# Eight expert tiles, scheduled from the counts of two query groups, interleaved with the routing of the last group

## The chip, the core and the metric

The kernel runs on one core of one Trainium2 chip. The metric is device time in microseconds. The kernel before takes 699.1 us, the median of three runs (698.22 to 701.25). TensorE multiplies matrices, VectorE (DVE) and ScalarE (ACT) work on SBUF and PSUM, GpSimd (POOL) does slower elementwise work and indirect DMAs, and SyncE (SP) only issues DMAs and waits on semaphores.

## The reference: one gated cross-attention block with a mixture of experts

The tensor x has 2048 tokens of width 256, the context 1601 keys. First comes attention, then a mixture of eight experts of which each token uses two; both are added to x through a tanh gate.

```python
x = x + tanh(g_xattn[0]) * xattn(layernorm(x), ctx_1024, mask, Wq, Wk, Wv, Wo)   # 16 heads of 64
x = x + tanh(g_ffn[0]) * ffn(layernorm(x), Wg, W1, W2, W3)

# ffn
gate_out = einsum('bsd,ed->bse', x, Wg)              # 8 experts
top_v, top_i = top_k(gate_out, 2)
probs = softmax(top_v)
for e in range(8):
    w_e = sum(probs * (top_i == e), axis=-1)
    h1 = einsum('bsd,hd->bsh', x, W1[e])             # 256 -> 512
    h2 = einsum('bsd,hd->bsh', x, W2[e])
    g = h1 * sigmoid(h1) * h2
    out = out + einsum('bsh,dh->bsd', g, W3[e]) * w_e[..., None]
```

All numbers are float32. The mask of the inputs leaves keys only among the last 401 of the context. The kernel tests this on the device and then takes a fast path that computes those keys alone; the profile is of this path.

## The kernel before, in words

The 2048 tokens are 16 tiles of 128, in four query groups of four tiles. Attention walks over 32 chunks (four groups times eight pairs of heads) of four steps each, so 128 "duos" (one token tile, two heads), as one software pipeline: `fast_attention` of each engine is a loop over the step n up to STEPS_FAST = 144, in which different duos stand at different places. In step n TensorE computes scores of duo n (L1134) and, of earlier chunks, the product with the values (L1159) and the output projection (L1169); VectorE masks and takes the maximum (L868), ScalarE exponentiates (L584), GpSimd scales (L471), VectorE transposes 32x32 blocks (L880), and SyncE and ScalarE regroup the blocks by DMA (`regroup`, L295). VectorE adds the projection to x (`residual`, L887). The tensors are handed on by semaphores; every engine executes its instructions in order.

Routing of a query group r is a function `routing(r, s)` on each engine, in stages s = 0 to 25: statistics and normalised rows on VectorE (L817, L838), transposes, logits and counts on TensorE (L1097, L1104, L1113 to L1115), choice of two experts on VectorE, softmax on ScalarE, and at the end an indirect DMA of GpSimd that scatters each token's row, with its weight and its number, into the region of its expert in `x_regrouped` in DRAM (L459). `taken` counts how far each region is filled. Group r is routed in the steps from ROUTE0 + 32 r = 47 + 32 r on, one stage a step, so groups 0, 1 and 2 beside attention; group 3 after the loop.

Then all engines meet in `attention_done`. VectorE computes a schedule from the counts of all groups (L980 to L1011): for each of the 39 possible tiles of 128 rows the expert and the first row. SyncE issues the weights of five experts (`load_expert`, L260 to L262) right behind the barrier, then zero rows that fill each region to a full tile (`write_pads`, half on SyncE, half on ScalarE), then the first four tiles (`load_tile`, L355), the stores of x, and the other three experts. GpSimd raises `experts_ready` for each expert that is in:

```python
            for e in range(NE):
                pool.wait_ge(expert_in[e], 48)
                pool.nop().then_inc(experts_ready, 1)
            pool.wait_ge(stored, 5 * 16)
```

TensorE waits for that in front of an expert's first product:

```python
            def first_hidden(s, buf, expert):
                ...
                pe.wait_ge(experts_ready, expert + 1)
```

An expert tile is pipelined over the engines: TensorE transposes its rows (L1308), multiplies by W1 and W2 (`hidden`, L1313), ScalarE applies silu and VectorE the gate (`gate`, L1018), TensorE transposes (L1332) and projects down (L1339), VectorE scales by the token's weight (L1030), and GpSimd adds the rows to the output by an indirect DMA (`add_tile`, L518). Four buffers hold tiles (RING = 4). 36 tiles run.

Of the kernel before, what the change touches and what calls it, by code (L numbers as in the profile page):

```python
# [53 lines left out]
EARLY = 5  # L54
RING = 4
# [6 lines left out]
STEPS_FAST = DUOS + 16  # L62
# [7 lines left out]
def build(nc, x, ctxT, mask, g_xattn, g_ffn, Wq, Wk, Wv, Wo, WgT, W1T, W2T, W3T, out):  # L70
    with ExitStack() as ctx:
# [10 lines left out]
        xnT = sb("xnT", [P, KT, S], F32)  # L82
# [38 lines left out]

        with ExitStack() as attn:
            wq_sb = sb("wq_sb", [P, KT, H * HD], F32, attn)
            wo_sb = sb("wo_sb", [P, HP, D], F32, attn)
            qT = sb("qT", [P, 2, GQ], F32, attn)

            with ExitStack() as fast:
                biases = sb("biases", [P, NT, LASTK], BF16, fast)
                kT = sb("kT", [P, HP, LASTK], F32, fast)
                v_sb = sb("v_sb", [P, NS, H, HD], F32, fast)  # L130
                ctx_last = sb("ctx_last", [P, KT, LASTP], F32, fast)
# [31 lines left out]
        with ExitStack() as ffn:  # L163
            w1_sb = sb("w1_sb", [P, KT, NE, FH], F32, ffn)
            w2_sb = sb("w2_sb", [P, KT, NE, FH], F32, ffn)
            w3_sb = sb("w3_sb", [P, HT, NE, D], F32, ffn)
            total = sb("total", [P, NE], F32, ffn)
            tiles = sb("tiles", [P, 4, NE], F32, ffn)
            has_tile = sb("has_tile", [P, NE, NT], F32, ffn)
            sched_f = sb("sched_f", [1, 2, NSCHED, NE], F32, ffn)  # L170
            leap = sb("leap", [1, NE], F32, ffn)
            sched_s = sb("sched_s", [1, 2, NSCHED], F32, ffn)
            n_tiles = sb("n_tiles", [1, 1], I32, ffn)
            sched = sb("sched", [1, 2, NSCHED], I32, ffn)
            pad_row = sb("pad_row", [1, NE], I32, ffn)
            xg = sb("xg", [P, RING, XW], F32, ffn)
            ids = sb("ids", [P, RING], I32, ffn)
            xgT = sb("xgT", [P, 2, KT, P], F32, ffn)
# [85 lines left out]
        def tiles_there(eng):  # L264
            eng.wait_ge(sched_ready, 2)
            return eng.value_load(n_tiles[0:1, 0:1], min_val=FULL, max_val=NG)
# [116 lines left out]
        def _(pool):  # L383
# [137 lines left out]
            for k in range(RING):  # L521
                add_tile(0, k)
# [885 lines left out]
```

## Time and profile before

| | |
|---|---|
| median of three runs | 699.1 us (698.22 to 701.25) |
| the profiled execution | 698.08 us |
| its span | 696.3 us |
| mean granted clock of TensorE | 0.961 of full speed |
| busy: TensorE | 628.6 us (90%) |
| busy: VectorE | 389.6 us (56%) |
| busy: GpSimd | 309.1 us (44%) |
| busy: ScalarE | 285.3 us (41%) |

The profiled execution is one run on its own: 1.8 us of its 698.08 lie outside the span, and it is 1.0 us under the median. The page also cuts the span into 40 slices of 17.4 us; a digit is the busy share of an engine in tenths, PEclk the clock that was granted to TensorE.

```profile
PE   4599999999999999999999994419999999999995
DVE  3676988888978879887799753221122222222221
```

A digit 9 is 90% or more. Slices 25 to 27 (about 418 to 470 us) are where TensorE's row drops to 4, 4 and 1: left of them stands attention, right of them the expert tiles. VectorE's row falls from mostly 7 to 9 in attention to 1 and 2 in the expert tiles. Read the rows below by their place in this picture.

### The profile page before, as it was taken

The numbers are of one execution on the slowest core, as the hardware profiler recorded it, in microseconds if no ns is written. First come the engines' busy times: TensorE is split into PE (matmuls) and PEld (weight loads), VectorE is DVE, ScalarE is ACT, GpSimd is POOL, SyncE is SP. The second block draws the span as 40 slices with busy tenths as digits, with TensorE's granted clock in tenths as the row PEclk, the third lists the DMA queues.
The fourth block names the chain that finished last, engine by engine and source line by source line (L and its number), as shares of the span: only waits on it lengthen the run. The fifth ranks groups of instructions, "written<-read, shape, count | busy, mean of one in ns | idle before, by whom it ended". The sixth has DMA issues, their size and how long they took to land.

```text
span 696.3 us, 10945 instructions
## 1 busy us (share of the span) xinstructions
PE 628.6 (90%) x2958; PEld 349.6 (50%) x2959; DVE 389.6 (56%) x1161; ACT 285.3 (41%) x742; POOL 309.1 (44%) x272
## 2 busy tenths in 40 slices
PE   4599999999999999999999994419999999999995
PEld 2344455454555444555545542405566666666663
DVE  3676988888978879887799753221122222222221
ACT  2456755565555555645465520102222222222221
POOL 2344655555555885646856452240233222222221
PEclk9899999999999999999999999558999999999998
DMA  8805776768674867565877683969332222222222
GB/s 278 297 1 121 172 162 142 173 140 176 141 155 107 189 167 177 125 155 129 204 153 173 124 194 110 373 192 353 90 60 45 45 45 45 45 44 46 45 45 35
DMA packets 92643, 95.25 MB, mean 137 GB/s; under 512 B 11056, under 2 KB 86704, under 8 KB 92592
## 3 DMA queue, kind: packets, MB, share of 16 engines
q1 hardware_dynamic: 69872, 71.54, 40.6%
q10 hardware_dynamic: 15936, 14.17, 8.9%
q0 software_dynamic: 6784, 8.95, 8.0%
q8 instruction: 22, 0.36, 0.2%
q14 instruction: 29, 0.24, 0.1%
HBM read 27.72 MB, written 12.36 MB: 58 GB/s over the span
## 4 chain that ended last, share of the span: by engine, by line
PE 69%; POOL 7%; SPq 6%; DMA 6%; DVE 5%; issue 4%; ACT 1%; ACTq 0%; POOLq 0%; DVEq 0%
PE ps_s L1313 14%; PE ps_s L1134 13%; PE ps_o L1159 13%; PE ps_o L1339 7%; PE ps_a L1169 7%; PE ps_a L1066 7%; POOL x_regrouped L459 3%; POOL probs L471 3%; DMA out_dram<-yg,ids 2%; PE ps_o L1145 2%; DMA wg_sb<-WgT_dram 2%; PE ps_t L1332 2%; DVE blocksT L880 2%; PE ps_a L1104 1%; DMA xg<-x_regrouped 1%
## 5 line engine op out<-in xcount | busy, mean ns | idle before, releaser
L471 POOL TENSOR_TENSOR probs<-probs,inv_sum 128x802 f32<-128x802 f32 x128 | 194.8, 1523 | 154.2 <-DVE inv_sum L859 153.4
L584 ACT ACTIVATE probs<-probs,neg_max 128x401 f32<-128x401 f32 x256 | 159.2, 624 | 146.8 <-DVE neg_max L868 146.7
L868 DVE CUSTOM_DVE_ANT_0 probs<-ps_s,biases 128x401 f32<-128x401 f32 x256 | 136.9, 572 | 52.6 <-PE ps_s L1134 52.1
L1313 PE MATMUL ps_s<-w_sb,xgT 128*128 x296 | 141.9, 603 | 1.4 <-ACT xgT L684 1.4
L880 DVE STREAM_TRANSPOSE blocksT<-probs 128x832 f32<-128x832 f32 x128 | 133.1, 1040 | 9.0 <-POOL probs L471 9.0
L518 POOL DMA_INDIRECT out_dram<-yg,ids x36 | 55.9, 1552 | 171.7 <-DVE yg L1030 128.3
L1159 PE MATMUL ps_o<-probsT,v_sb 128*64 128x512 f32 x512 | 123.8, 606 | 3.5 <-DMA probsT<-blocksT 3.5
L1134 PE MATMUL ps_s<-kT,qT 64*128 64x201 f32 (+1 forms) x1024 | 121.9, 357 | 1.4 <-DMA wg_sb<-WgT_dram 1.4
L1134 PEld LDWEIGHTS ps_s<-kT,qT 64*128 64x128 f32 x1024 | 82.8, 187 | 78.9 <-DVE neg_max L868 42.2
L1018 DVE TENSOR_TENSOR gated<-ps_s,silu 128x512 f32<-128x512 f32 x37 | 25.6, 692 | 136.3 <-PE ps_s L1313 136.3
L1313 PEld LDWEIGHTS ps_s<-w_sb,xgT 128*128 128x128 f32 x296 | 54.1, 194 | 41.6 <-issue 39.9
L697 ACT COPY gatedT<-ps_t 128x512 f32<-128x512 f32 x36 | 21.1, 586 | 125.9 <-PE ps_t L1332 125.9
L1169 PE MATMUL ps_a<-wo_sb,oT 128*128 128x256 f32 x256 | 64.9, 397 | 4.6 <-ACT qT L541 2.6
L1339 PE MATMUL ps_o<-w_sb,gatedT 128*128 x288 | 68.2, 379 | 0.0
L1066 PE MATMUL ps_a<-xnT,wq_sb 128*128 128x512 f32 x128 | 63.1, 616 | 0.8 <-ACT xnT L545 0.8
L1159 PEld LDWEIGHTS ps_o<-probsT,v_sb 128*64 128x64 f32 x512 | 31.5, 137 | 57.2 <-issue 52.7
L1169 PEld LDWEIGHTS ps_a<-wo_sb,oT 128*128 128x128 f32 x256 | 46.6, 192 | 18.7 <-ACT qT L541 9.2
L1339 PEld LDWEIGHTS ps_o<-w_sb,gatedT 128*128 128x128 f32 x288 | 51.9, 190 | 5.6
L584 ACT ACTIVATION_READ_ACCUMULATOR probs<-probs,neg_max 128x1 f32 x256 | 47.8, 187 | 0.0
L1030 DVE TENSOR_SCALAR yg<-ps_o,xg 128x256 f32<-128x256 f32 x36 | 17.4, 484 | 48.1 <-PE ps_o L1339 39.5
L684 ACT COPY xgT<-ps_t 128x256 f32<-128x256 f32 x38 | 14.1, 372 | 53.3 <-PE ps_t L1308 53.3
L459 POOL DMA_INDIRECT x_regrouped<-rows,place x32 | 31.6, 988 | 9.7 <-issue 8.0
(127 smaller groups left out, 421.9 us busy)
## 6 DMA issues: line engine op xcount, KB each, us to landing
probsT<-blocksT SPq DMA_DIRECT2D x288, 96.0 KB
probsT<-blocksT SPq DMA_DIRECT2D x96, 128.0 KB
probsT<-blocksT ACTq DMA_DIRECT2D x96, 96.0 KB
xg<-x_regrouped SPq DMA_DIRECT2D x39, 129.0 KB, 2.1
probsT<-blocksT ACTq DMA_DIRECT2D x32, 128.0 KB
w_sb<-W1T_dram SPq DMA_DIRECT2D x8, 512.0 KB, 8.3
w_sb<-W2T_dram SPq DMA_DIRECT2D x8, 512.0 KB, 8.6
w_sb<-W3T_dram SPq DMA_DIRECT2D x8, 512.0 KB, 10.7
```

The costliest lines, as they stand in the source:

```text
L459: pool.indirect_dma_start(out=x_regrouped, out_offset=bass.IndirectOffsetOnAxis(ap=place[:, c, t:t + 1], axis=0), in_=rows[:, c, t, :], in ...
L471: pool.tensor_tensor(duo, duo, inv_sum[:, u:u + 2].unsqueeze(2).to_broadcast([P, 2, LASTK]), ALU.mult)\
L518: pool.indirect_dma_start(out=out, out_offset=bass.IndirectOffsetOnAxis(ap=ids[:, k % RING:k % RING + 1], axis=0), in_=yg[:, k % 2, :], in ...
L584: act.activation(probs[:, b, 0:LASTK], probs[:, b, 0:LASTK], ACT.Exp, bias=neg_max[:, b:b + 1], scale=-1.0, accum_out=sum_exp[:, b:b + 1]) ...
L868: dve.tensor_tensor_reduce(probs[:, b, 0:LASTK], ps_s[u % 4][:, 0:LASTK], biases[:, tile, :], HD ** -0.5, 3e38, ALU.add, ALU.min, neg_max[ ...
L880: dve.transpose(blocksT[:, c % 2, :, :, t * 32:(t + 1) * 32].rearrange("p c u n -> p u c n"), probs[:, u:u + 2, :].rearrange("p u (c n) -> ...
L1066: mm = pe.matmul(ps_a[:, :], wq_sb[:, k, p * P:(p + 1) * P], xnT[:, k, i * GQ:(i + 1) * GQ], start=(k == 0), stop=(k == KT - 1))
L1134: mm = pe.matmul(ps_s[(2 * d + odd) % 4][:, k0:k1], qT[h0:h0 + HD, c % 2, t * P:(t + 1) * P], kT[h0:h0 + HD, c % HP, k0:k1], start=True, s ...
L1159: mm = pe.matmul(ps_o[odd * HD:(odd + 1) * HD, :], v_sb[:, s, 2 * (c % HP) + odd, :], probsT[:, c % 2, s, :, odd, :], start=(s == 0), stop ...
L1169: mm = pe.matmul(ps_a[:, n * D:(n + 1) * D], oT[:, c % 4, t * P:(t + 1) * P], wo_sb[:, c % HP, :], start=(c == 2 * g), stop=(c == 2 * g + 1))
L1313: mm = pe.matmul(bank[:, :], xgT[:, buf, k, :], w[:, k, bass.ds(expert, 1), :].squeeze(1), start=(k == 0), stop=(k == KT - 1))
L1339: mm = pe.matmul(ps_o[:, 0:D], gatedT[:, k, :], w3_sb[:, k, bass.ds(expert, 1), :].squeeze(1), start=(k == 0), stop=(k == HT - 1))
```

## The change

Eight expert tiles are run before the rest, and group 3 is routed beside them.

- A first schedule is computed from the counts of groups 0 and 1, on VectorE, in five pieces behind the routing stages of steps 106 to 110. It names the first eight tiles that are already full. `schedule(later, ops)` holds both schedules, 21 operations and two that write the table; the second is computed in the old place of the first, behind group 3's routing, from all counts less the eight tiles.
- The stages of group 3's routing are dealt out to the first eight tiles by the table BESIDE, on every engine: stages 0 to 7 stand ahead of tile 0, 8 to 10 ahead of tile 1, and so on.
- The barrier `attention_done` is gone from the fast path. SyncE issues expert 0 when the last scores are masked, waits until the last regrouped blocks have landed and loads eight tiles (RING = 8), then experts 1 to 3, then 4 to 7. The weights lie by expert in one tensor `w_sb`, in memory that attention used.
- `experts_ready` is now raised by SyncE, behind all of these issues, and no longer by GpSimd.
- The pads are all written by SyncE; x is stored in four pieces, three of them in attention (chunks 13, 21 and 29).
- The last two output projections use banks of their own and go at step 138, and TensorE waits for two weights (`wo_in`, `wg_in`) where it uses them, not at the start of attention.

SyncE in the place behind the last attention transfer, before (`L260` to `L262` are `load_expert`, `L257` the pads, `L355` `load_tile`):

```order
L260 DMA w1_sb<-W1T_dram 128x2x512 [waits attention_done]
L261 DMA w2_sb<-W2T_dram 128x2x512
L262 DMA w3_sb<-W3T_dram 128x4x256
...
L344 DMA x_regrouped<-pads 128x258 [waits pads_made]
L256 TENSOR_LOAD pad_row [waits pad_rows_ready,pads_made]
L256 ISA x2
L257 ISA
L257 DMA x_regrouped<-pads 128x258
...
L269 TENSOR_LOAD sched [waits sched_ready,scattered,padded]
...
L355 DMA xg<-x_regrouped 128x258
```

And of the change (`L269` is `load_expert`, `L344` `load_tile`; the rows from `L394` on stand behind the last weights and carry the wait for all eight experts):

```order
L269 DMA w_sb<-W1T_dram 128x2x512 [waits masked_ready]
L269 DMA w_sb<-W2T_dram 128x2x512
L269 DMA w_sb<-W3T_dram 128x4x256
L277 TENSOR_LOAD sched [waits sched_ready,scattered,probsT1_in,probsT0_in]
...
L344 DMA xg<-x_regrouped 128x258
...
L269 DMA w_sb<-W1T_dram 128x2x512
L269 DMA w_sb<-W2T_dram 128x2x512
L269 DMA w_sb<-W3T_dram 128x4x256
...
L269 DMA w_sb<-W1T_dram 128x2x512 [waits pv_ready]
...
L394 DMA out_dram<-pads 128x256 [waits expert0_in,expert1_in,expert2_in,expert3_in,expert4_in,expert5_in,expert6_in,expert7_in,pads_made]
L336 DMA out_dram<-xs 128x4x256 [waits group_added]
...
L264 TENSOR_LOAD pad_row [waits pad_rows_ready,pads_made]
```

Expert 0 and the tile loads have moved ahead of the other weights, and the pads behind them; `x_regrouped<-pads` and the signals of `experts_ready` come after the twenty-fourth weight transfer.

VectorE at the first gate, before (`L1018` is `gate`, `L1026` and `L1030` scale a tile's output):

```order
L1010 TENSOR_SCALAR sched<-sched_s 1x39 [waits route]
L1011 TENSOR_SCALAR sched<-sched_s 1x39
L1018 TENSOR_TENSOR gated<-ps_s1,silu 128x512 [waits h2_ps,silu_ready]
L1018 TENSOR_TENSOR gated<-ps_s1,silu 128x512 [waits gatedT_ps,h2_ps,silu_ready]
L1026 CAST ids<-xg 128x1 [waits xg0_in]
L1030 TENSOR_SCALAR yg<-ps_o,xg 128x256 [waits y_ps]
```

And of the change (`L1074` is `gate`; `L847` to `L868` are routing stages of group 3, up to its normalised rows):

```order
L1074 TENSOR_TENSOR gated<-ps_s1,silu 128x512 [waits h2_ps,silu_ready]
L847 BN_STATS r_halves<-xs 128x6 [waits group_added]
L847 BN_STATS r_halves<-xs 128x6 x3
L853 BN_AGGR r_mean_var<-r_halves 128x2 [waits stats_taken]
L853 BN_AGGR r_mean_var<-r_halves 128x2 x3
L757 TENSOR_SCALAR var<-r_mean_var 128x4 [waits stats_ready]
...
L868 TENSOR_SCALAR rows<-xs,r_mean_var,var 128x256 [waits scattered,newton]
L868 TENSOR_SCALAR rows<-xs,r_mean_var,var 128x256 x3
L1074 TENSOR_TENSOR gated<-ps_s1,silu 128x512 [waits gatedT_ps,h2_ps,silu_ready]
L1082 CAST ids<-xg 128x1 [waits xg0_in]
L1086 TENSOR_SCALAR yg<-ps_o,xg 128x256 [waits y_ps]
```

The statistics of group 3 now stand between the gate of tile 0 and the gate of tile 1.

VectorE at step 106 of attention, before (`L880` transposes blocks, `L859` and `L868` belong to the next duos):

```order
L880 STREAM_TRANSPOSE blocksT<-probs 128x2x13x32 [waits scaled,probsT0_in]
L859 RECIPROCAL inv_sum<-sum_exp 128x2 [waits probs_ready]
L887 SCALAR_TENSOR_TENSOR xs<-ps_a,tanh_g,xs 128x512 [waits wo_ps]
L868 ISA probs,neg_max<-ps_s2,biases 128x401 [waits blocks_ready,scores_ready]
L868 ISA neg_max 128x1
```

And of the change (`L974`, `L953` and `L962` are the same operations; `L897` to `L909` are the first five of `schedule`):

```order
L974 STREAM_TRANSPOSE blocksT<-probs 128x2x13x32 [waits scaled,probsT0_in]
L897 TENSOR_SCALAR base<-number 1x8 [waits routed]
L899 TENSOR_TENSOR total<-taken,base 1x8 [waits route]
L901 SCALAR_TENSOR_TENSOR has_tile<-total,fill 1x128 [waits route]
L906 TENSOR_REDUCE in_all<-has_tile 1x8 [waits route]
L909 COPY sums<-in_all 1x8 [waits route]
L953 RECIPROCAL inv_sum<-sum_exp 128x2 [waits probs_ready]
L981 SCALAR_TENSOR_TENSOR xs<-ps_a,tanh_g,xs 128x512 [waits wo_ps]
L962 ISA probs,neg_max<-ps_s2,biases 128x401 [waits blocks_ready,scores_ready]
L962 ISA neg_max 128x1
```

Each operation of the schedule waits for the one ahead of it (`route`), and the mask of the next duo stands behind five of them.

The diff, cut to its core (constants, SyncE, GpSimd, ScalarE, VectorE, TensorE):

```diff
-EARLY = 5
-RING = 4
+RING = 8
+N1 = RING
...
-STEPS_FAST = DUOS + 16
+BESIDE = ((0, 1, 2, 3, 4, 5, 6, 7), (8, 9, 10), (12, 13, 14, 15, 16), (17, 18, 19, 20, 21, 22, 23), (24, 25), (), (), ())
+SCHED_STEP = 106
+LAST_WO = DUOS + 10
+STEPS_FAST = DUOS + 12
...
+        def wo_bank(g, half):
+            return ps_s[2 + half] if g == CHUNKS // 2 - 1 else ps_a
+
+        def half_bank(r, half):
+
+            return ps_s[2] if isinstance(r, int) and r == NR - 1 and half == 1 else ps_a
+
...
+                    if c in (13, 21, 29):
+                        store(c // 8 - 1)
+                sp.wait_ge(masked_ready, 2 * DUOS)
+                load_expert(sp, 0)
                 for slot in range(2):
                     sp.wait_ge(probsT_in[slot], 16 * REGROUP * CHUNKS // 2)
-                sp.nop().then_inc(attention_done, 1)
+                sp.wait_ge(sched_ready, 2)
+                sp.wait_ge(scattered, 16 * 2 * GT * 2)
+                for k in range(N1):
+                    load_tile(0, k)
+                for e in range(1, 4):
+                    load_expert(sp, e)
+                sp.wait_ge(pv_ready, CHUNKS)
+                for e in range(4, NE):
+                    load_expert(sp, e)
...
+            for e in range(NE):
+                sp.wait_ge(expert_in[e], 48)
+                sp.nop().then_inc(experts_ready, 1)
             sp.wait_ge(pads_made, 2)
+            sp.dma_start(out[S:, :], pads[:, 0:D]).then_inc(stored[NR], 16)
+            store(NR - 1)
             sp.dma_start(x_regrouped[NOWHERE:, :], pads[:, :]).then_inc(padded, 16)
-            write_pads(sp, 0, NE // 2)
+            write_pads(sp, 0, NE)
             sp.wait_ge(padded, 16 * (NE + 1))
             sp.wait_ge(scattered, 16 * 2 * NT)
-            sp.wait_ge(sched_ready, 2)
-
...
-            for e in range(NE):
-                pool.wait_ge(expert_in[e], 48)
-                pool.nop().then_inc(experts_ready, 1)
-            pool.wait_ge(stored, 5 * 16)
...
+            for n in range(NR - 1):
+                pool.wait_ge(stored[n], 16)
+            for k in range(N1):
+                for s in BESIDE[k]:
+                    routing(NR - 1, s)
                 add_tile(0, k)
+            for n in (NR - 1, NR):
+                pool.wait_ge(stored[n], 16)
             with pool.Fori(1, FULL // RING) as i:
...
-            write_pads(act, NE // 2, NE)
...
+            def schedule(later, ops):
...
+                if SCHED_OPS - 1 in ops:
+                    dve.wait_ge(route, SCHED_OPS * (2 if later else 1))
+                    dve.tensor_scalar(sched[:, 1, s0:s1], experts_of, float(NE - 1), None, ALU.min).then_inc(sched_ready, 1)
+                    dve.tensor_scalar(sched[:, 0, s0:s1], rows_of, float(NOWHERE), None, ALU.min).then_inc(sched_ready, 1)
+                    if later:
+                        dve.sem_inc(pad_rows_ready, 1)
...
+                    if n == LAST_WO + 1:
+                        residual(CHUNKS // 2 - 1, 1)
...
+                    if SCHED_STEP <= n < SCHED_STEP + 5:
+                        if n == SCHED_STEP:
+                            dve.wait_ge(routed, 2)
+                        schedule(False, range(5 * (n - SCHED_STEP), min(5 * (n - SCHED_STEP) + 5, SCHED_OPS)))
-                for s in range(LAST_STAGE + 1):
-                    routing(NR - 1, s)
...
-            dve.wait_ge(attention_done, ENGINES)
...
             gate(0)
-            for k in range(RING):
+            for k in range(N1):
+                for s in BESIDE[k]:
+                    routing(NR - 1, s)
+                if k == 4:
+                    dve.wait_ge(routed, NR)
+                    schedule(True, range(SCHED_OPS))
...
             def fast_attention():
                 pe.wait_ge(k_ready, HP)
                 pe.wait_ge(wv_in, 16)
-                pe.wait_ge(wo_in, 16)
-                pe.wait_ge(wg_in, 16)
...
+                        if n == 18:
+                            pe.wait_ge(wo_in, 16)
+                        if n == LAST_WO:
+                            pe.wait_ge(masked_ready, 2 * DUOS)
                         out_projection((n - 18) // 8, (n - 18) // 4 % 2)
+                        if n == LAST_WO:
+                            out_projection((n - 18) // 8, 1)
...
-            with pe.Fori(0, FULL // RING) as i:
+            for k in range(N1):
+                for s in BESIDE[k]:
+                    routing(NR - 1, s)
+                if k == N1 - 1:
+                    pe.wait_ge(sched_ready, 4)
+                ffn_tile(0, k)
```

## Rows read from the trace of the kernel before

**Rows 1.** TensorE in order of time: start us, us, what ran [idle before <-releaser].
```profile
32.91 1.71 PE L1134 MATMUL ps_s<-kT,qT 64*128 64x201 f32 x8 [1.45 <-DMA wg_sb<-WgT_dram]
...
354.09 1.99 PE L1169 MATMUL ps_a<-wo_sb,oT 128*128 128x256 f32 x8 [1.26 <-ACT qT L541]
...
380.96 0.66 PE L1097 MATMUL ps_a<-ident,rows 128*128 128x128 f32 x4
...
393.22 1.95 PE L1104 MATMUL ps_a<-wg_sb,rowsT 128*128 128x8 f32 x16
...
407.19 1.04 PE L1115 MATMUL ps_a<-both,ones 128*128 128x32 f32 x8
...
421.15 3.65 PE L1159 MATMUL ps_o<-probsT,v_sb 128*64 128x512 f32 x16 [3.48 <-DMA probsT<-blocksT]
...
428.38 1.99 PE L1169 MATMUL ps_a<-wo_sb,oT 128*128 128x256 f32 x8 [0.84 <-DVE xs L887]
...
467.53 0.66 PE L1308 MATMUL ps_t<-ident,xg 128*128 128x128 f32 x2 [18.16 <-DMA xg<-x_regrouped]
...
468.84 6.29 PE L1313 MATMUL ps_s<-w_sb,xgT 128*128 x8 [0.66 <-ACT xgT L684]
476.08 1.98 PE L1313 MATMUL ps_s<-w_sb,xgT 128*128 x4 [0.73 <-ACT xgT L684]
...
493.50 0.44 PE L1308 MATMUL ps_t<-ident,xg 128*128 128x128 f32 x2 [1.65 <-DMA xg<-x_regrouped]
```

**Rows 2.** The chain that ended last, in order of time: start us, us, link.
```profile
517.24 1.73 PE ps_o L1339 x8
...
523.06 1.73 PE ps_o L1339 x8
```

**Rows 3.** SyncE's DMA issues in order of time (same columns).
```profile
414.67 3.19 SPq L295 DMA_DIRECT2D probsT<-blocksT  x5
...
431.35 0.40 SPq L260 DMA_DIRECT2D w_sb<-W1T_dram  x1
...
437.12 1.46 SPq L260 DMA_DIRECT2D w_sb<-W1T_dram  x1
...
444.89 1.14 SPq L262 DMA_DIRECT2D w_sb<-W3T_dram  x1
...
454.61 4.12 SPq L257 DMA_DIRECT2D x_regrouped<-pads  x4
...
465.35 3.66 SPq L355 DMA_DIRECT2D xg<-x_regrouped  x4
```

**Rows 4.** Windows: us, busy (count) PE PEld DVE ACT POOL, PEclk, DMA share, GB/s.
```profile
435.00:440.00 5.00, 2.20 (x8) 1.43 (x8) 1.72 (x7) 0.70 (x2) 1.42 (x3) 0.50 1.06 380
...
433.00:434.00 1.00, 0.00 (x0) 0.00 (x0) 0.86 (x8) 0.00 (x0) 0.00 (x0) 0.56 0.69 270
...
474.00:475.00 1.00, 1.00 (x4) 0.37 (x3) 0.00 (x0) 0.00 (x0) 0.00 (x0) 0.96 1.04 347
```

**Rows 5.** VectorE in order of time (columns as in rows 1).
```profile
431.41 1.40 DVE L817 BATCH_NORM_STATS2 r_halves<-xs 128x6 f32<-128x256 f32 x4 [0.24 <-DVEq L892]
...
435.45 1.38 DVE L838 TENSOR_SCALAR rows<-xs,r_mean_var,var 128x256 f32<-128x256 f32 x4
...
453.57 0.16 DVE L980 CAST pad_row<-taken 1x8 int32<-1x8 f32 x1 [5.83 <-issue]
...
458.57 0.35 DVE L1011 TENSOR_SCALAR sched<-sched_s 1x39 int32<-1x39 f32 x1
...
475.23 0.69 DVE L1018 TENSOR_TENSOR gated<-ps_s,silu 128x512 f32<-128x512 f32 x1 [16.31 <-PE ps_s L1313]
```

**Rows 6.** VectorE's waits, 346 to 376: total us, count, mean.
```profile
DVE probs L868 <- PE ps_s L1134: 0.6, 2, 0.3
```

**Rows 7.** DMA issues: count, KB each, median us from issue to landing.
```profile
w_sb<-W3T_dram SPq DMA_DIRECT2D x8, 512.0 KB, 10.7
...
x_regrouped<-pads ACTq DMA_DIRECT2D x4, 129.0 KB, 3.2
```

More of the change, by code:

```diff
@@ L210, in build @@
         attention_done = sem("attention_done")
-        stored = sem("stored")
+        stored = [sem(f"stored{n}") for n in range(NR + 1)]
         carried = sem("carried")
@@ L316, in _, with store, load_tile @@
             sp.dma_start(wg_sb[:, :, :], WgT.rearrange("(k p) e -> p k e", p=P)).then_inc(wg_in, 16)
+            def store(g):
+                sp.wait_ge(group_added, g + 1)
+                sp.dma_start(out[g * GQ:(g + 1) * GQ, :].rearrange("(t p) d -> p t d", p=P),
+                             xs[:, GT * g:GT * g + GT, :]).then_inc(stored[g], 16)
+            def load_tile(i, k):
+                s = RING * i + k
+                if not first(s, RING):
+                    sp.wait_ge(y_ready, s - RING + 2)
+                row = table(sp, 0, s, NOWHERE)
+                sp.dma_start(xg[:, k % RING, :], x_regrouped[bass.ds(row, P), :]).then_inc(xg_in[k % RING], 16)
             with sp.If(last_block_only(sp)):
@@ L962, in full_attention @@
                 dve.nop().then_inc(attention_done, 1)
-                with dve.Fori(0, NR) as r:
+                with dve.Fori(0, NR - 1) as r:
                     for s in range(LAST_STAGE + 1):
                         routing(r, s)
+                dve.wait_ge(routed, NR - 1)
+                schedule(False, range(SCHED_OPS))
             with dve.Else():
                 full_attention()
-            dve.wait_ge(attention_done, ENGINES)
-            steps = [0]
-            def step(ins):
-                steps[0] += 1
-                ins.then_inc(route, 1)
-                dve.wait_ge(route, steps[0])
@@ L1309, in transpose_x, with hidden @@
                 mm.then_inc(xgT_ps, 1)
-            def hidden(s, buf, expert, w, bank, done):
+            def hidden(s, buf, expert, n, bank, done):
                 for k in range(KT):
-                    mm = pe.matmul(bank[:, :], xgT[:, buf, k, :], w[:, k, bass.ds(expert, 1), :].squeeze(1), start=(k == 0), stop=(k == KT - 1))
+                    mm = pe.matmul(bank[:, :], xgT[:, buf, k, :],
+                                   w_sb[:, bass.ds(expert, 1), (n * KT + k) * FH:(n * KT + k + 1) * FH].squeeze(1),
+                                   start=(k == 0), stop=(k == KT - 1))
                 mm.then_inc(done, 1)
@@ L1325, in second_hidden @@
                     pe.wait_ge(gated_ready, s)
[L1326 removed]
+                hidden(s, buf, expert, 1, ps_s[1], h2_ps)
             def transpose_gated(s):
@@ L1362, in ffn_tile @@
                 project_down(s, now)
-            with pe.Fori(0, FULL // RING) as i:
+            for k in range(N1):
+                for s in BESIDE[k]:
+                    routing(NR - 1, s)
+                if k == N1 - 1:
+                    pe.wait_ge(sched_ready, 4)
+                ffn_tile(0, k)
+            with pe.Fori(1, FULL // RING) as i:
                 for k in range(RING):
```

225 lines of the change are left out of this document (116 added, 109 removed).

## Prediction

> **What bounds the kernel now.** I read the profile in five steps. First the timeline of TensorE, which nearly never idles, except in one place: its last attention matmul starts at 428.38 and takes 1.99, and then, but for small routing matmuls, nothing runs until the first token tile is transposed at 467.53; the first expert matmul is at 468.84 [rows 1]. Behind that place the chain of waits is TensorE alone, one tile every 523.06 - 517.24 = 5.82 us [rows 2]. So 38 us between attention and experts are what this change can win, and whatever it puts into the tile period or into a TensorE-bound attention step is paid in full. Third, SyncE's timeline: it starts to issue expert weights at 431.35 and is held up by the queue. The first issue takes 0.40, but from the tenth (437.12) to the end of the fifteenth (444.89 + 1.14 = 446.03) two experts take 8.9 us [rows 3], while the transfers run at 380 GB/s [rows 4], about 4.1 us for the 1.57 MB of an expert. SyncE executes in order, so anything behind these issues waits. Fourth, VectorE: the last group's statistics begin at 431.41, normalised rows are ready at 435.45 + 1.38 = 436.8, the schedule is computed from 453.57 to 458.57 + 0.35 = 458.9, and the first gate is done at 475.23 + 0.69 = 475.9 [rows 5]. Fifth, VectorE's waits and the DMA landings, used below.
>
> **When the first expert matmul can start.** It no longer needs the last group: eight full tiles come from the counts of two groups. It needs tile 0, expert 0, and the count of loaded experts, and that count is now given by SyncE, behind its own issues of all 24 weight transfers. So:
> - In the old run SyncE's last attention transfer is issued by 414.67 + 3.19 = 417.9 [rows 3]; the last landed by 421.1, where TensorE's wait for it ends [rows 1].
> - Attention ends later. The first schedule adds 23 small VectorE instructions in steps 106 to 110. The 23 of the old schedule (453.57 to 458.9, 5.3 us) are the nearest rows [rows 5]; five of them had 312 elements and have 64 or 8 now, and some waits fall beside other work, so I take 4.5. These steps lie where VectorE is already late: TensorE waits 1.26 us at 354.09 for a copy that follows VectorE [rows 1], and VectorE itself waits for TensorE's scores only 0.6 us in 346 to 376 [rows 6]. So 4.5 - 0.6 = 3.9 reaches TensorE (bounds 0, if the stall were ScalarE's own, and 5.3). At the start TensorE no longer waits for two weights that it does not use yet; that wait was 1.45 us [rows 1], of which I credit 0.5, since VectorE still waits for one of them. The net is +3.4. The three stores now put between attention transfers cost nothing as long as SyncE's wait before each chunk covers them; without that cover, an issue each, about 1 us.
> - SyncE then issues expert 0 (hidden: the landing wait lasts to 421.1 + 3.4 = 424.5), eight tile loads at 3.66 / 4 = 0.92 each [rows 3], until 431.8, and 21 weight transfers: 14.7 us for the first fifteen as before (431.35 to 446.03) and 8.9 for six more. That is 455.4, and 455.5 with the signal. Bounds: 440.3, if every issue took 0.40, and 465.0, if SyncE were free only when the last weights, issued at 454.3, have landed 10.7 later [rows 7]. I take 455.5, because the old run shows the same mix on the same queue.
>
> So expert work starts 468.84 - 455.5 = 13.3 us earlier, not 38. TensorE idles about 22 us before it and starts at the lower clock, as it did before. The last group's routing does not use that gap either: VectorE's first gate stands ahead of it and waits for the first expert matmuls.
>
> The Trainium skill, "DMA: Bandwidth & Descriptors", section "Issuing engines are not separate DMA queues", says that the sequencer's time to start a DMA is usually small beside the DMA. By that rule the 21 issues would be over at about 440. The trace does not agree here: issues of the same 512 KB take 1.1 to 1.5 us once the queue is full [rows 3].
>
> **From the first expert matmul to tile 8.** Count from that matmul (time 0). In the old run the eighth tile's down projection starts at 523.06 - 468.84 = 54.2 [rows 1, 2], with one 1.65 us wait for a tile's rows at 493.50 [rows 1], which goes: all eight tiles are in SBUF.
> - TensorE gets the routing matmuls: two groups of transposes, 0.66 each, sixteen matmuls for the logits, 1.95, ten for the counts at 1.04 / 8 each, 1.3 [rows 1]. Together 4.6, in full.
> - The routing's other work lies beside tiles. Gate 0 is done at 475.9 - 468.84 = 7.1, the normalised rows 5.4 later at 12.5 [rows 5]; TensorE ends tile 0 at about 13.2 and does not wait. The expert choice and the table switches fall into tiles 2 and 3, behind 5.8 us each. The scatters share GpSimd with the adds of finished tiles; two output buffers cover them.
> - Tiles 1 to 3 end at 13.2 + 3 x 5.8 + 4.6 = 35.2. VectorE scales tile 3's output (35.9) and computes the second schedule (23 instructions, taken as 5.6): 41.5. Its gate of tile 5 stands behind that and is done at 42.2; TensorE needs it one projection into tile 5, at 35.2 + 5.8 + 1.7 = 42.7, so it is covered, barely. SyncE writes eight pad blocks alone, where SyncE and ScalarE wrote four each: 0.9 to start, 8 x 4.12 / 4 = 8.2 [rows 3], to 50.6; landing 3.2 [rows 7]: 53.8; the load of tile 8, 2.2 from its issue to the transpose (465.35 to 467.53) and 0.7 to read the table: 56.7.
> - TensorE wants tile 8 inside tile 6, at 35.2 + 2 x 5.82 + 3.9 = 50.7. It stands still for 6.0 (bounds 3 and 9, with pad writes at 0.8 or at 1.46 each; the latter is the slow weight issue of rows 3).
> - The clock: after the last attention matmul (430.4) it went from full, 2.4 GHz, to half, 1.2 GHz, inside 433 to 434, and came back at the start of 474 to 475 [rows 4], though in the 3.48 us wait at 421.15 the matmuls kept their pace [rows 1]. A wait of 6.0 should lose it. Eight expert matmuls took 6.29 at the lower clock against 2 x 1.98 at the higher [rows 1]: 2.3 lost (bounds 0 and 3.5).
>
> Sum behind the start: 4.6 - 1.65 + 6.0 + 2.3 = +11.2. From tile 8 on the period is TensorE's 5.82 again, and the tail is the old one.
>
> **Sum.** -13.3 + 11.2 = -2.1. The profiled execution of before took 698.1 us (the median of the runs is 699.1), so 696.0. A difference under 0.5%, 3.5 us, cannot be told from no change here.
>
> **Rivals.**
> 1. *The queue gives SyncE back only when the last weights have landed*, and the first tile starts at 465.0. For it: that issues wait at all, with landings of 10.7 us. Against: fifteen issues of 7.9 MB were over 14.7 us after the first began, when 380 GB/s had moved 5.6 MB at most. Price: 468.84 - 465.0 = 3.8 won, 11.2 lost: 705.5, slower. The break-even is a first tile at 457.6; from 461.1 on it is measurably slower.
> 2. *VectorE's added work is absorbed and the tile-8 wait does not take the clock.* For it: ScalarE stands between VectorE and TensorE at 354.09. Against: rows 6, VectorE hardly waits. Price: 3.9 and 2.3 less, 689.8.
> 3. *Issues stay short*: each weight issue takes 0.40 and the start is at 440.3, 15.2 earlier than forecast: 680.8. For it the first issue in rows 3, against it the tenth and the fifteenth. This is what the rule of the Trainium skill above would give.
> 4. *The change does what it says*, the tiles begin right behind attention at about 434 (430.4 + 3.4) and the whole routing lies beside them: 468.84 - 434 = 34.8 won, 4.6 - 1.65 = 3.0 lost, 666. Against: the signal that an expert is in stands behind every weight issue, and VectorE's gate 0 ahead of the routing.
>
> **How the numbers follow.** Forecast 0.62 with its own range 690 to 700 (start 453 to 458, tile-8 wait 3 to 9, clock 0 to 3.5); rival 1 0.14; rival 2 0.12; rival 3 0.09; rival 4 0.03. About 0.40 of the forecast's 0.62 lies within 3.5 us of before (its centre is 2.1 below), 0.19 lower, 0.03 higher. With rivals 2, 3 and 4 faster that is 0.43; rival 1 puts 0.12 in slower and 0.02 in same, as its start may lie between 457.6 and 461.1, and I move 0.04 more from same to slower for waits among the handoffs that I set at nothing: same 0.38, slower 0.19. The range leaves out rivals 3 and 4 and the far end of rival 1: 686 to 703.
>
> **What would show it.** Right: SyncE's weight issues solid to about 455 and TensorE's first expert matmul directly behind their end; VectorE's statistics of the last group after its first gate; one TensorE wait of about 6 us for tile 8's rows, with the lower clock behind it; waits of about 5 us in all, in place of the 1.26, near step 110. Wrong: a first expert matmul before 445 or after 460, a tile-8 wait under 3 or over 9, or waits over 2 us at a routing handoff.

## The result, and the profile after

The changed kernel takes 701.64 us (median of 20 runs, 697.98 to 704.92), the one before 699.17 (20 runs, 696.72 to 702.39). The ratio is 1.0032, with a 95% interval of 1.0017 to 1.0047: 2.2 us slower. The forecast was 696.0 and faster; the time lies inside the range, on the wrong side of no change. The profiled execution of after took 703.82, 2.2 above its median, with a span of 702.1, which is 5.8 longer than the span of before. The steps below add up to these 5.8; by the medians some 3 of them are spread between executions.

TensorE in order of time in the kernel after (columns as in rows 1; `L1374` is the product with W1 or W2, `L1369` transposes a tile's rows, `L1402` projects down, `L1219` and `L1229` are the attention's last two products):

```profile
350.20 0.95 PE L1194 MATMUL ps_s<-kT,qT 64*128 64x201 f32 x8 [0.79 <-DVE neg_max L962]
...
357.14 2.89 PE L1229 MATMUL ps_a<-wo_sb,oT 128*128 128x256 f32 x8 [3.19 <-ACT qT L573]
359.96 1.69 PE L1194 MATMUL ps_s<-kT,qT 64*128 64x201 f32 x8
...
426.47 5.27 PE L1219 MATMUL ps_o<-probsT,v_sb 128*64 128x512 f32 x16 [5.36 <-DMA probsT<-blocksT]
...
461.24 6.70 PE L1374 MATMUL ps_s<-w_sb,xgT 128*128 x8 [23.98 <-SPq L392]
...
507.75 1.99 PE L1402 MATMUL ps_o<-w_sb,gatedT 128*128 x8 [1.52 <-issue]
510.68 1.98 PE L1374 MATMUL ps_s<-w_sb,xgT 128*128 x4 [0.95 <-ACT xgT L710]
...
520.11 0.69 PE L1369 MATMUL ps_t<-ident,xg 128*128 128x128 f32 x2 [5.29 <-DMA xg<-x_regrouped]
520.59 3.62 PE L1402 MATMUL ps_o<-w_sb,gatedT 128*128 x8
524.01 2.55 PE L1374 MATMUL ps_s<-w_sb,xgT 128*128 x4
...
528.77 1.89 PE L1402 MATMUL ps_o<-w_sb,gatedT 128*128 x8
```

The first expert matmul starts at 461.24, where it was 468.84 [rows 1]: 7.6 won. Its wait of 24 us is put down to `L392`, SyncE's signal. The eighth tile's down projection is 528.77 - 461.24 = 67.5 behind it, where it was 54.2 [rows 1, 2]: 13.3 lost. The net is 5.7 of the 5.8.

SyncE's issues in the kernel after (start, us, what, count):

```profile
427.30 9.33 SPq L344 DMA_DIRECT2D xg<-x_regrouped  x8
436.67 0.43 SPq L269 DMA_DIRECT2D w_sb<-W1T_dram  x1
...
442.90 1.27 SPq L269 DMA_DIRECT2D w_sb<-W3T_dram  x1
...
459.71 0.81 SPq L269 DMA_DIRECT2D w_sb<-W3T_dram  x1
...
503.23 11.41 SPq L265 DMA_DIRECT2D x_regrouped<-pads  x8
518.08 8.17 SPq L344 DMA_DIRECT2D xg<-x_regrouped  x7
```

Weight issues run from 436.67 to 460.52 without a gap, and the first matmul follows 0.7 behind their end. The pads take 11.41, and tile 8 is loaded 3.4 behind them.

VectorE in the kernel after (columns as in rows 5):

```profile
468.06 0.69 DVE L1074 TENSOR_TENSOR gated<-ps_s,silu 128x512 f32<-128x512 f32 x1 [31.05 <-PE ps_s L1374]
468.67 1.39 DVE L847 BATCH_NORM_STATS2 r_halves<-xs 128x6 f32<-128x256 f32 x4
...
496.76 0.21 DVE L897 TENSOR_SCALAR base<-number 1x8 f32<-1x8 f32 x1
...
502.22 0.16 DVE L945 TENSOR_SCALAR sched<-sched_s 1x31 int32<-1x31 f32 x1
```

The last group's statistics follow the first gate, and the second schedule is done at 502.4, 41.1 behind the first expert matmul (41.5 was forecast). The windows of after (columns as in rows 4) show the clock behind the waits:

```profile
426.00:427.00 1.00, 0.53 (x2) 0.29 (x4) 0.00 (x0) 0.00 (x0) 0.86 (x1) 0.68 0.63 185
...
519.00:520.00 1.00, 0.00 (x0) 0.00 (x0) 0.00 (x0) 0.00 (x0) 0.00 (x0) 0.50 0.48 132
525.00:526.00 1.00, 1.00 (x4) 0.42 (x3) 0.00 (x0) 0.00 (x0) 0.99 (x1) 0.83 0.49 130
```

In the wait for tile 8 the granted clock is down to 0.50 (1.2 GHz), and it comes back in 525 to 526.

### The profile page after: what moved, and what is told of

Same layout as the page of the kernel before. It is cut to its first block, busy times and chain, and to the rows that moved or that the text cites. A ratio compares the mean times of both kernels' runs of the same rounds, so it can differ in the third digit from the quotient of the medians.

```text
span 702.1 us, 10838 instructions
## 1 busy us (share of the span) xinstructions
PE 628.4 (90%) x2958; PEld 348.4 (50%) x2959; DVE 392.7 (56%) x1187; ACT 287.9 (41%) x744; POOL 309.9 (44%) x272
## 4 chain that ended last, share of the span: by engine, by line
PE 66%; issue 9%; SPq 7%; DMA 6%; POOL 6%; DVE 4%; ACT 2%; ACTq 0%; POOLq 0%; DVEq 0%
PE ps_s L1194 13%; PE ps_s L1374 12%; PE ps_o L1219 12%; PE ps_a L1127 7%; PE ps_o L1402 7%; PE ps_a L1229 6%; SPq L269 3%; POOL probs L505 3%; POOL x_regrouped L493 2%; DMA out_dram<-yg,ids 2%; PE ps_o L1205 2%; PE ps_s L1121 2%; DVE blocksT L974 2%; PE ps_t L1395 2%; DMA w_sb<-W3T_dram 2%
## 5 line engine op out<-in xcount | busy, mean ns | idle before, releaser
L962 DVE CUSTOM_DVE_ANT_0 probs<-ps_s,biases 128x401 f32<-128x401 f32 x256 | 136.8, 572 | 52.9 <-PE ps_s L1194 51.0
L1374 PE MATMUL ps_s<-w_sb,xgT 128*128 x296 | 143.2, 608 | 25.8 <-SPq L392 24.0
L974 DVE STREAM_TRANSPOSE blocksT<-probs 128x832 f32<-128x832 f32 x128 | 133.2, 1041 | 9.1 <-POOL probs L505 9.1
L1219 PE MATMUL ps_o<-probsT,v_sb 128*64 128x512 f32 x512 | 124.9, 611 | 5.7 <-DMA probsT<-blocksT 5.7
L1074 DVE TENSOR_TENSOR gated<-ps_s,silu 128x512 f32<-128x512 f32 x37 | 25.6, 691 | 150.4 <-PE ps_s L1374 137.8
L1374 PEld LDWEIGHTS ps_s<-w_sb,xgT 128*128 128x128 f32 x296 | 54.4, 196 | 66.4 <-issue 64.7
L1402 PE MATMUL ps_o<-w_sb,gatedT 128*128 x288 | 69.9, 387 | 1.5 <-issue 1.5
L1229 PE MATMUL ps_a<-wo_sb,oT 128*128 128x256 f32 x240 | 60.7, 396 | 4.9 <-ACT qT L573 4.6
L1219 PEld LDWEIGHTS ps_o<-probsT,v_sb 128*64 128x64 f32 x512 | 31.7, 137 | 60.3 <-issue 53.8
L1402 PEld LDWEIGHTS ps_o<-w_sb,gatedT 128*128 128x128 f32 x288 | 53.0, 194 | 7.7 <-issue 1.8
L1229 PEld LDWEIGHTS ps_a<-wo_sb,oT 128*128 128x128 f32 x240 | 43.6, 191 | 17.4 <-ACT qT L573 11.2
L1127 PEld LDWEIGHTS ps_a<-xnT,wq_sb 128*128 128x128 f32 x128 | 21.8, 189 | 24.0 <-issue 24.0
## 6 DMA issues: line engine op xcount, KB each, us to landing
w_sb<-W1T_dram SPq DMA_DIRECT2D x8, 512.0 KB, 10.3
```

The lines of the kernel that those rows point to most:

```text
L962: dve.tensor_tensor_reduce(probs[:, b, 0:LASTK], ps_s[u % 4][:, 0:LASTK], biases[:, tile, :], HD ** -0.5, 3e38, ALU.add, ALU.min, neg_max[ ...
L974: dve.transpose(blocksT[:, c % 2, :, :, t * 32:(t + 1) * 32].rearrange("p c u n -> p u c n"), probs[:, u:u + 2, :].rearrange("p u (c n) -> ...
L1127: mm = pe.matmul(ps_a[:, :], wq_sb[:, k, p * P:(p + 1) * P], xnT[:, k, i * GQ:(i + 1) * GQ], start=(k == 0), stop=(k == KT - 1))
L1219: mm = pe.matmul(ps_o[odd * HD:(odd + 1) * HD, :], v_sb[:, s, 2 * (c % HP) + odd, :], probsT[:, c % 2, s, :, odd, :], start=(s == 0), stop ...
L1229: mm = pe.matmul(wo_bank(g, half)[:, n * D:(n + 1) * D], oT[:, c % 4, t * P:(t + 1) * P], wo_sb[:, c % HP, :], start=(c == 2 * g), stop=(c ...
L1374: mm = pe.matmul(bank[:, :], xgT[:, buf, k, :], w_sb[:, bass.ds(expert, 1), (n * KT + k) * FH:(n * KT + k + 1) * FH].squeeze(1), start=(k ...
```

## The experiments

Theory: two waits on SyncE's order decide. The count of loaded experts stands behind all weight issues, and tile 8 behind eight pad writes. Rivals: the queue itself holds SyncE; the new VectorE work was free; the routing behind the first gate costs.

**The count between the issues.** SyncE raises the count inside its issue loop:

```diff
-                for e in range(1, 4):
-                    load_expert(sp, e)
+                load_expert(sp, 1)
+                signal(0)
+                for e in range(2, NE):
...
+                    load_expert(sp, e)
+                    if e >= 3:
+                        signal(e - 2)
```

> One part undone: SyncE raises the count of loaded experts between its weight issues (expert 0's behind the issue of expert 1, each later one two experts behind), instead of behind all 24 transfers. Theory (the start of the experts is set by SyncE's own order of issue): the first expert matmul moves from 461.2 to 440 to 441, since the issues of expert 1 end at 439.4 and the signal takes 0.7; TensorE's idle 24.0 us before it shrinks to about 3; all that stands behind moves along, so the time is 701.6 - 21 = about 681 (677 to 686). Rival (the queue holds SyncE until what it has issued has landed, 10 us): the first matmul not before 447, the time 687 or more. Second rival (the routing of the last group and the load of tile 8 do not move with the start): the wait for tile 8 grows by what the start wins, and the time falls by less than 5.

Measured: 680.12, ratio to before 0.9714 (0.9681 to 0.9746). TensorE:

```profile
438.65 5.39 PE L1381 MATMUL ps_s<-w_sb,xgT 128*128 x8 [2.40 <-SPq L348]
...
497.61 0.69 PE L1376 MATMUL ps_t<-ident,xg 128*128 128x128 f32 x2 [9.38 <-DMA xg<-x_regrouped]
```

The start moved by 22.6 us and the time by 21.5. Of the 24 us TensorE keeps 2.4, while SyncE issues expert 1; the rest was SyncE's program order: expert 0 and tile 0 lay in SBUF (tile 0's rows are transposed at 435.85). The rival that the queue gives SyncE back only with the landing falls, as does the second. The wait for tile 8 is larger, 9.38, since the waits of 1.52 and 0.95 ahead of it are not there (0.16 is left), but tile 8 comes 59.0 behind the first expert matmul, as in after (58.9): it goes along with the start.

**The first schedule behind attention.** Two operations must stay, since the routing of the next group changes `taken`:

```diff
-                    if SCHED_STEP <= n < SCHED_STEP + 5:
+                    if n == SCHED_STEP:
                         ...
+                        schedule(False, range(2))
+                    if n == DUOS + 2:
+                        schedule(False, range(2, SCHED_OPS))
```

> One part moved: of the first schedule's 23 VectorE instructions two stay in step 106 and 21 go behind VectorE's last block transpose (step 130), where it idles 12 us. Theory (the 23 instructions in steps 106 to 110 reach TensorE nearly in full): the 4.4 us by which TensorE runs behind the old kernel from 361 on become about 0.4, its last wait for a regrouped block ends at about 422.5 instead of 426.5, the first expert matmul is at 457, the time 701.6 - 4 = 697.6 (696 to 699.5). Rival (the stores of x between SyncE's attention transfers, or noise of one execution, make attention late): the delay stays over 3 and the time at 701 to 702. Second rival: the schedule is now late for the tile loads, and the start moves by less than 2.

Measured: 697.53, ratio 0.9953 (0.9930 to 0.9976). The time is as expected, but the trace is not:

```profile
355.58 3.67 PE L1230 MATMUL ps_a<-wo_sb,oT 128*128 128x256 f32 x8 [1.81 <-ACT qT L573]
...
458.73 3.79 PE L1375 MATMUL ps_s<-w_sb,xgT 128*128 x5 [22.66 <-SPq L392]
```

(The second row ends with its view, after five of the eight matmuls.) With two operations left the wait is 1.81, 0.55 over the 1.26 of before; with 23 it is 3.19, and 0.79 before it, 2.7 over. That part of the theory holds in every profile: 3.19 in all eight with 23 operations, 1.81 or 1.82 in all five with two. But here the eight matmuls behind the 1.81 take 3.67 where they took 1.99 [rows 1]: the clock was at 0.50 in 356 to 359. So the start moved by 2.5 only, and not by 4. The rest of the shorter execution stands behind the start, where the edit changes nothing: the eight pads took 10.34 instead of 11.41 and the wait for tile 8 was 3.67. Of the 4 us I count the 2.1 of the waits as shown.

**Pads on two queues.**

```diff
-            write_pads(sp, 0, NE)
+            write_pads(sp, 0, NE // 2)
...
+                if k == 5:
+                    write_pads(act, NE // 2, NE)
```

> One part undone: of the eight pad blocks SyncE writes four and ScalarE four, as before; ScalarE's four stand ahead of its copy for tile 5. Theory (the wait for tile 8 is SyncE's eight pad writes, 11.4 us): they end at about 509 instead of 514.6, tile 8's rows are there when TensorE wants them at 514.8, the wait of 5.3 and the slow matmuls behind it (2.7) go, and ScalarE's four issues, about 1 us each, put 2 to 4 us on TensorE at tile 5: 701.6 - 8 + 3 = 696.6 (693.5 to 698.5). Rival (the scatters of the last group, issued until 507.4, or a slow read of x_regrouped set the wait): the wait stays over 3 us, and the time is 701 or more.

Measured: 695.93, ratio 0.9937 (0.9914 to 0.9960). TensorE:

```profile
507.56 1.99 PE L1404 MATMUL ps_o<-w_sb,gatedT 128*128 x8 [2.81 <-issue]
...
514.39 0.44 PE L1371 MATMUL ps_t<-ident,xg 128*128 128x128 f32 x2 [0.97 <-DMA xg<-x_regrouped]
514.67 1.96 PE L1404 MATMUL ps_o<-w_sb,gatedT 128*128 x8
```

The wait for tile 8 is 0.97 and the clock stays (1.96 where after had 3.62); 2.81 at tile 5 is the price, 1.3 more than in after. The scatters of the last group did not set the wait.

**Statistics first.** On VectorE the routing stages 0 to 7 stand ahead of the first gate:

```diff
+            for s in AHEAD:
+                routing(NR - 1, s)
             gate(0)
```

> One part moved: on VectorE the last group's statistics and normalised rows (routing stages 0 to 7) stand ahead of the gate of tile 0, so they run while TensorE waits for the experts, and the rows are ready at about 443 instead of 474. Theory (behind a start set by SyncE these 5.4 us were hidden beside tile 0, where TensorE never waited for them): no change, 701.6 (700 to 703). Rival (the handoff costs TensorE or delays the gate of tile 1, which ends at 474.7 behind them): the period from tile 0 to tile 1 shrinks and the time falls by 2 or more.

Measured: 700.11, ratio 0.9993 (0.9976 to 1.0009). The rows are ready at 448.8, later than expected, because VectorE stood still for 6 us first with no releaser named; TensorE starts at 461.12 and has no wait less at a routing handoff, as expected. Still the ratio is 0.4% under that of after, and I have no mechanism for it; in its one profile the pads took 10.36 and the wait for tile 8 was 3.59, which differs between executions of other kernels too. Not settled.

**All of it together**, in two forms: the count between the issues (expert 0's right behind the tile loads), the schedule behind attention and the routing one tile earlier; then the same with ScalarE writing four pads, two ahead of tile 4 and two ahead of tile 5:

```diff
-BESIDE = ((0, 1, 2, 3, 4, 5, 6, 7), (8, 9, 10), ...
+AHEAD = (0, 1, 2, 3, 4, 5, 6, 7)
+BESIDE = ((8, 9, 10), (12, 13, 14, 15, 16), ...
...
-                if k == 4:
+                if k == 3:
```

> Three parts together: the first schedule behind attention, the count raised between the weight issues (expert 0's right behind the tile loads), and the last group's routing one tile earlier on all engines (stages 0 to 7 ahead of the gate of tile 0, 8 to 10 beside tile 0, and so on; second schedule ahead of tile 3). Pads on SyncE alone. Theory: the first expert matmul at 438.65 - 3 - 1 = about 434.7; the load of tile 8 is ready 59.0 - 5.8 = 53.2 behind it and wanted 49.6 behind it, so TensorE's wait of 9.4 becomes about 3.6, after which matmuls keep their pace: 680.1 - 4 - 5.8 = 670 (668 to 672). Rival (the tile-8 wait is tied to SyncE's finishing of the weights, not to the routing): the wait grows to about 13 and the time stays near 680.

> As early_one_queue, and of the eight pad blocks ScalarE writes four, two ahead of tile 4 and two ahead of tile 5. Theory: the pads are written 4.5 us sooner, tile 8's rows are ready 48.7 behind the first expert matmul, ahead of the 49.6 at which TensorE wants them; two issues of 1.04 fit into the 3 us in which ScalarE waits in each tile: no wait, 666 (664 to 669). Rival (ScalarE's issues cost TensorE as much as they win, as the 2.8 us wait in pads_on_two suggests): 669 or more.

Measured: 676.46, ratio 0.9657 (0.9618 to 0.9695), and 673.07, ratio 0.9604 (0.9585 to 0.9622). Both are 6 to 7 us over what was expected. TensorE in the first:

```profile
442.53 0.66 PE L1169 MATMUL ps_a<-ident,rows 128*128 128x128 f32 x4 [3.53 <-DVE rows L876]
...
492.03 0.69 PE L1380 MATMUL ps_t<-ident,xg 128*128 128x128 f32 x2 [5.83 <-DMA xg<-x_regrouped]
```

The start is at 435.1, as expected. But with the routing one tile earlier TensorE wants the rows of the last group 7.4 us behind its first expert matmul, and they are not ready: that costs 3.5. The early start alone did not cost it. With the count between the issues the experts started at 438.65, TensorE wanted the rows 12.3 behind that, and no wait over 0.5 us stands there.

Tile 8 comes 56.9 behind the start instead of the 53.2 expected, and the routing is not what holds it: the second schedule is done at 470.4, but SyncE waits for the weights to land, issues the stores until 473.6 and begins its pads at 475.53. That half of the rival was right.

```profile
475.53 10.01 SPq L266 DMA_DIRECT2D x_regrouped<-pads  x8
```

In the second form tile 8 is there in time, but 3.55 us are lost at tile 5, and the clock with them (eight matmuls take 3.77 where they take 1.89 at full clock):

```profile
480.67 3.77 PE L1415 MATMUL ps_o<-w_sb,gatedT 128*128 x8 [3.55 <-issue]
```

**The gate between statistics and rows.** VectorE does stages 0 to 5, the gate of tile 0, then 6 and 7, and TensorE transposes the rows inside tile 0:

```diff
+                if last and s == 0:
+                    for n in WITHIN:
+                        routing(NR - 1, n)
```

> As early_one_queue, and the new wait of 3.5 us that TensorE has there for the last group's normalised rows is attacked: VectorE does the statistics, then the gate of tile 0, then the rows, and TensorE transposes them inside tile 0, behind the second product of tile 1. Theory: the wait goes, but SyncE's pads, which began at 475.5, can move by only 1.8, since SyncE is busy with the last weights and the stores until 472.8; so TensorE's wait for tile 8 grows from 5.8 to about 7.5 and the time falls by 1.8: 676.5 - 1.8 = 674.7 (673 to 676). Rival (tile 8 follows the tiles, not SyncE): the full 3.5 is won, 673 or less.

> As early_two_queues with the same edit. Theory: the wait of 3.9 us for the rows goes; tile 8, loaded at 486.7 there, moves by 1.8 and TensorE, 3.5 earlier, waits about 1.4 for it; the unexplained 3.6 us at tile 5, where ScalarE's copy starts late, stays: 673.1 - 3.9 + 1.4 = 670.6 (669 to 672.5). Rival (the late copy of ScalarE belongs to its pad writes running into the scatters and moves with them): 667 or less, or 674 and more.

Measured: 670.03, ratio 0.9593 (0.9530 to 0.9656), and 666.56, ratio 0.9537 (0.9493 to 0.9582), the fastest kernel here, 33 us under before. Both times lie in the rival's range, but the first profile does not bear out its mechanism. SyncE's pads began 3.8 earlier (471.69 where they began at 475.53), but the first tile load was already 3.4 earlier (422.07 where 425.46), ahead of everything that the edit moves: near step 106 the eight matmuls behind the wait of 1.81 took 1.99 here and 3.68 there.

```profile
471.69 9.53 SPq L267 DMA_DIRECT2D x_regrouped<-pads  x8
```

The second schedule is done at 466.0, 5.7 ahead of the pads, so SyncE still sets tile 8, as the theory had it. From the first expert matmul to tile 8's transposes it takes 54.7 where it took 56.9: of the wait of 3.5 for the rows that is 2.3 won, and the wait for tile 8 stays (5.70). The rest of the 6.4 between the medians is not explained. In the second form the wait for the rows is gone too, and that at tile 5 to 6 is 1.59 where it was 3.55, with the clock kept; that ScalarE's lateness moved with its pad writes is the rival's reading, and no run shows it apart. TensorE in the fastest:

```profile
354.67 1.99 PE L1250 MATMUL ps_a<-wo_sb,oT 128*128 128x256 f32 x8 [1.81 <-ACT qT L584]
...
433.51 3.69 PE L1395 MATMUL ps_s<-w_sb,xgT 128*128 x8 [0.66 <-SPq L350]
...
473.55 1.98 PE L1395 MATMUL ps_s<-w_sb,xgT 128*128 x4 [1.59 <-issue]
...
484.17 0.44 PE L1390 MATMUL ps_t<-ident,xg 128*128 128x128 f32 x2 [0.67 <-DMA xg<-x_regrouped]
```

The experts start 35.3 us earlier than in before, one wait of 1.59 is left of those at tiles 5 and 6, and that for tile 8 is 0.67.

**The two small waits at tiles 5 and 6.** In after, ScalarE's copy for tile 5 (507.01) starts 2.7 us behind the end of TensorE's transposes with no semaphore late (the trace names only `remote`), and a moment later ScalarE's next copy and VectorE's gate are late too. Three kernels put 100 idle instructions into the programs of ScalarE, of ScalarE and VectorE, and of TensorE; a fourth holds the pads back (`sp.wait_ge(y_ready, 7)` ahead of them). One execution each. In after:

```profile
503.69 0.60 PE L1395 MATMUL ps_t<-ident,gated 128*128 128x128 f32 x4
507.01 0.59 ACT L723 COPY gatedT<-ps_t 128x512 f32<-128x512 f32 x1 [6.19 <-remote]
```

> The changed kernel with 100 idle instructions (each raises a semaphore that nobody waits for) in ScalarE's program between its copy of tile 0's rows and its first silu, where it stands still for 26 us. One look, at ScalarE's copy for tile 5, which started about 2.7 us after TensorE's transposes there with no semaphore late (507.01, waited for: remote) and at its copy for tile 7 (509.94, 1.8 late). Theory (the late start is ScalarE's own code being loaded, so it belongs to a place in its program): it moves three or more tiles ahead, and ScalarE's instructions of tile 5 start within 0.5 us of what they wait for. Rival (pad writes, scatters and loads of that moment, 503 to 510, hold the engines up, or code loading that runs into them): it stays at tiles 5 and 6. The time is within the spread, 698 to 705.

> As act_100_more, and 100 idle instructions in VectorE's program too, ahead of the gate of tile 0, where it stands still for 31 us. Theory: VectorE's late gate of tile 6 (509.95, 1.9 us behind the silu that it needs, waited for: remote) moves ahead as well, so TensorE has neither the 1.5 nor the 0.95 us wait at 507 to 511. Rival: both stay.

> The changed kernel with 100 idle instructions in TensorE's program, behind the first transposes, where it stands still for 24 us. One look at TensorE's two waits of 1.5 and 0.95 us at tile 5 and 6 (about 46.5 and 49.4 us behind the first expert matmul), which 100 more instructions on ScalarE and VectorE did not move. Theory (TensorE's own code is loaded there): both go from tile 5 and 6, to a tile about three ahead. Rival (they belong to the moment, in which pads and scatters are written): both stay. The time is within the spread, 698 to 706.

> The changed kernel with SyncE's eight pad writes held back until the output of tile 5 is scaled, some 8 us later. Theory (the 1.5 and 0.95 us waits of TensorE at tile 5 and 6 come from the pad writes): they go from there; tile 8 is 8 us later, TensorE waits about 5.3 - 2.5 + 8 = 11 us for it, and the time is about 710. Rival (a place in a program): both waits stay, the wait for tile 8 is about 13.

Measured: 702.66, 705.67, 703.50 and 707.82. TensorE in the third, and in the fourth:

```profile
507.51 1.99 PE L1403 MATMUL ps_o<-w_sb,gatedT 128*128 x8 [1.53 <-issue]
510.41 1.98 PE L1375 MATMUL ps_s<-w_sb,xgT 128*128 x4 [0.91 <-ACT xgT L711]
```

```profile
509.43 1.98 PE L1375 MATMUL ps_s<-w_sb,xgT 128*128 x4 [0.89 <-issue]
...
524.14 0.69 PE L1370 MATMUL ps_t<-ident,xg 128*128 128x128 f32 x2 [10.58 <-DMA xg<-x_regrouped]
```

100 more instructions in any of the three programs move neither wait: 1.54 and 0.94, 1.54 and 0.92, 1.53 and 0.91. The theory of a place in one of these programs falls. With the pads held back TensorE's wait of 1.5 is gone and that of 0.9 stays. But ScalarE's copy for tile 5 is still 1.3 late there (505.81, behind transposes that end at 504.51), which TensorE's other work just covers. It is also 1.3 late in the first form of all together (473.41), where the pads begin only at 475.53. So the pads lengthen the first wait, and the late copy does not need them. In both cases GpSimd issues the last group's scatters at that time (502.80 to 507.57, 471.19 to 475.97); no run holds these back. What delays a copy that reads no DMA, and what the second wait is, stays open.

## Why the prediction was wrong

**The step that failed is the start of the experts**, "That is 455.4, and 455.5 with the signal". The mechanism was right, SyncE's issues gate it, and the largest term too: 21 weight issues took 460.52 - 436.67 = 23.85, where 23.6 was forecast. The prediction had itself named a start after 460 as a sign of being wrong. Three smaller terms were mis-sized, all the same way:

- The landing wait ends at 426.47 instead of 424.5. The added VectorE work reached TensorE with 2.7 of waits and, since the clock fell behind the wait of 3.19, 0.90 + 0.74 of slower matmuls: 4.4 instead of 3.9. (The slower matmuls belong to this execution: in three kernels of the experiments the eight took 1.99 behind the same 3.19.) The 0.5 credited for the two weights that TensorE no longer waits for at the start did not come (TensorE ran 0.2 late there, not early). The other 0.7 came in the last chunk.
- The eight tile loads took 9.37 from the first to the first weight, instead of 7.3. I divided a merged row by its count. The row of four [rows 3] holds four issues but only the three reads of the table between them: they start at 465.4 to 468.7, which is 1.1 apart and not 0.92. In after a period is 1.17, and 0.8 more passes ahead of the first.
- From the last issue to the first matmul 0.7 pass, and not 0.1.

1.9 + 2.0 + 0.8 + 0.3 + 0.6 make 5.6 of the 5.7 between 455.5 and 461.24. This alone is more than the 2.1 that was forecast to be won; the prediction put the break-even at 457.6, and the start fell beyond it. It is not one execution: in the six kernels of the experiments that leave the first schedule and the count as they are, the start is at 460.6 to 463.1.

**Behind the start** the loss was 13.3, and 11.2 was forecast. The wait for tile 8 was 5.29 (6.0), the clock behind it about 2.6 (2.3: the 6.28 from 520.11 to the next transposes at 526.39 are 3.7 at full clock), the routing matmuls 3.6 (4.6), the old wait of 1.65 went. Not foreseen were the waits of 1.52 and 0.95 at tiles 5 and 6; about 1.0 lies in gaps below 1 us. That 5.29 is so near 6.0 is luck: the pads took 11.41 and not 8.2, and tile 8's rows were there 58.9 behind the start and not 56.7, but the waits ahead of it made TensorE want them at 53.6 and not at 50.7. That the gate of tile 5 is "covered, barely" was right for VectorE, but ScalarE was late there.

**The rivals.** Rival 1 gave the nearer time (705.5) by a mechanism that the first experiment refutes. Rival 2 was wrong in both halves. Rivals 3 and 4 name times that kernels reach once the count is raised early: 680.1, and 666.6 with the tile-8 wait gone, where 680.8 and 666 stood. The nearness is partly chance: the issues did not stay short, as rival 3 had it, and the kernels changed more than these rivals did. Against rival 4 stood the signal behind every weight issue and VectorE's gate ahead of the routing. Only the signal cost: with the gate ahead of the routing TensorE has no wait at the handoff, neither behind the late start nor behind that at 438.65.

The rule of the Trainium skill that was weighed ("DMA: Bandwidth & Descriptors", "Issuing engines are not separate DMA queues") compares one issue with its own DMA, and so it does not give the time of 21 in a row. Here one issue took 1.14 us in the mean (0.43 at the first, 2.07 at the longest), against a median of 10.3 from issue to landing, and the 21 held SyncE for 23.85.

## What to carry to other kernels

A signal that an engine raises in program order is as late as everything that the engine issues ahead of it: put it right behind the one transfer that it stands for. A row that merges n instructions holds n - 1 of the gaps; take the period from the start of the first to the start of the last. When work is moved ahead and the start that it stands behind moves too, ask again whether what it needs is ready, and price a wait on TensorE with the clock that it may lose.

## What was not expected of the hardware

TensorE's clock fell behind short waits, and not each time. Behind a wait of 3.48 sixteen matmuls took 3.65 in before [rows 1]; at the same place, behind 3.47, they took 5.35 in the kernel with the count between the issues:

```profile
425.17 5.35 PE L1226 MATMUL ps_o<-probsT,v_sb 128*64 128x512 f32 x16 [3.47 <-DMA probsT<-blocksT]
```

Behind 1.81 eight took 3.67 in one kernel and 1.99 in another. That is 1.7 us at one place, and it differs between executions.

Eight pad writes of 129 KB by one queue took 10.3 to 11.4 us in six kernels with the late start in which nothing about them differed, and TensorE's wait for tile 8 was 3.6 to 3.7 with the short ones and 5.3 to 5.6 with the long ones. Held back until 511.48, behind the last scatter, the same eight took 8.11.
